# Another interleaving of the same steps in a two-layer attention and mixture-of-experts kernel

### Which function is being tuned?

```python
x = L0_attn_x                                   # (4, 512, 128), float32
xn = _layernorm(x, axis=-1)
x = x + _L0_attn_ref(xn, ...) + _L0_ffn_ref(xn, ...)   # causal attention; LN, causal attention, LN, router, 8 experts of 4*128
xn = _layernorm(x, axis=-1)
x = x + _L1_attn_ref(xn, ...) + _L1_ffn_ref(xn, ...)   # full attention; router, 8 experts, 128 hidden
return x
```

### What was edited?

Only the string `SCORE` is another. It has the same letters, each as many times, so the steps, the instructions of each and the order within each chain stay; where the chains stand against each other and which bank a step writes are new from the ninth mark to the last. The 20 rows of the string are cut here to the first two and the last two.

```diff
@@ -99,26 +99,26 @@
 SCORE = """
-AAAAAAAA6A6A0AAAAKKAKA1A6M2M4M0M2M4M0M2M4M0A6T4M2M0M4M2A6AS0KS4M2S0AAM4M0T6M2S4AVM0S4A6AS2M0M4S2AKKVM0S2T6M4M0S2M4S2
-VVM0M2AS4S0VAS4AS2M0VM4T6S0LM2AS4VVS0S4HM2VM0S4S2VS0AM4VT6M2AVS0S4VM2S0M4VS0M2VS4M0A6M2S4VT0A6S4S2M0M4A6AHS2S0S4AM2K
...
-S2VS0HM4S2J6S0S4M2VS0M2S4VM0S2M4VS0M2VHT6S4M0S2F6S4M0S2VHS4M0M2VS4HM0VS2M4S0M2S4M0VS2M4HT6HS0VS2M4M0VM2S4VS0M4VS2M0S
-4H6S2S0VT6S4S2G6VHS0GG6VGGS4S2S0VJ6S4S2VS0S4VS2J6VVJ6G2HI0HI4G6J0HJ6HJ1J0HJ6H1G
+AAAAAAAA6A6A0AAKAAAKA1KM2M4M0M2M4M0M2M4M0T6M2A4M0M2M4S0A6S2S0A4S2KM0T6M2AS4VAAM0M2VS4M0KAVM2M4M0S2A6M4S2M0AKM2VS4T6M
+0S4AM2S4M0AVS2M4M0S4AM2VT6S0VS4AS2VM0M4M2AS0VS4S0M2S4AVT6S0M2AS4VS0VVS4M0HM2VS4A6M0S2VVM4HT6A2S0S4A6KAM0S2AKAVM4S2S0
...
+J6S0S2VM4S0VM2S4M0VS2M4VM0S2HF6S4M0S2M4VS2M0HI4M2I0T6M4M2VS0M4J6HS2M0S4VS2M4HT6VS0M2S4VHS0M2G6S4VS0M2S4J6S0M2VS4M0VM
+2S4H6S0S2S4VT6VS0GS2G6GGVS4S0S2J6VS4S0VS2S4VS0G6VJ4HVG6I2I0HHHJ6J2J3J6HJ2HJ3H6G
 """
```

More of the change, by code:

```diff
@@ L101 @@
 SCORE = """
-AAAAAAAA6A6A0AAAAKKAKA1A6M2M4M0M2M4M0M2M4M0A6T4M2M0M4M2A6AS0KS4M2S0AAM4M0T6M2S4AVM0S4A6AS2M0M4S2AKKVM0S2T6M4M0S2M4S2
-VVM0M2AS4S0VAS4AS2M0VM4T6S0LM2AS4VVS0S4HM2VM0S4S2VS0AM4VT6M2AVS0S4VM2S0M4VS0M2VS4M0A6M2S4VT0A6S4S2M0M4A6AHS2S0S4AM2K
-VKM0S4M2VAM4S0VVT6M2S0M4KVM2S0M4HS0S2VM0M4S2VT6S0M2VM4M0S2VS4S2M0S4HVM2S0M4S2VHVT6S0HM2M4VM0S2VS4M2VVM0M4S2H6HLS0M2H
-T4A5HS0A6S2HS4M0VM2M4S0A6S2HS0VM4S2VT0HA1AS4S2H6VM4AFM0S2KAVS4S2VVVM4FKS0S2A6VF2M4LLM0LVE2AE4E0F6E2E4FAE0FE2O6KOT2AE
-4O6M0M2M4OAE0O6M2M4S0OVS2M0S4VHO6M2M0S4OE2F6E4M0F6E2E4M0M2O6M4M0M2OAE4E0O6T0S2AM4M0OE2O0OVAS4M2S0O6T0S4S2M0OS4S0VVVF
@@ L107 @@
[L107 to L116, removed]
@@ L117 @@
-M4J6HVS0M4S2VVFS0M4S2J6VKS0HS4M2VF6GKH0S4S2FVI0I4FVF6M2M0VE4HF6T2FG3E0E4VFE2E0M4GM2O6M0S4M2OM0S4E2O6M4S0S2OS4M0M2VE4
-E0O6GOS2M4M0VO6M2M4M0OE2E4E0O6VVHM2M4M0OE2E4HT6E0T6F4G5E2M0M4O6HM2S0HM4OM2M0E4HO6M2M0S4OM2S4F0H1O6M4S2M0OS4FM2S0FVI4
-T6I0F4VF6S2S4F0J1FS2S4J6VKFS2S0M4J6VS2FM4KS0J6S2VKS4M0M2J6M4I0I2T6M4VM0S2J6S4M0VM2S4VM0S4S2J6M0S4VM2S4VS0M4S2T6VS0M4
-S2VS0HM4S2J6S0S4M2VS0M2S4VM0S2M4VS0M2VHT6S4M0S2F6S4M0S2VHS4M0M2VS4HM0VS2M4S0M2S4M0VS2M4HT6HS0VS2M4M0VM2S4VS0M4VS2M0S
-4H6S2S0VT6S4S2G6VHS0GG6VGGS4S2S0VJ6S4S2VS0S4VS2J6VVJ6G2HI0HI4G6J0HJ6HJ1J0HJ6H1G
+AAAAAAAA6A6A0AAKAAAKA1KM2M4M0M2M4M0M2M4M0T6M2A4M0M2M4S0A6S2S0A4S2KM0T6M2AS4VAAM0M2VS4M0KAVM2M4M0S2A6M4S2M0AKM2VS4T6M
@@ new lines @@
+0S4AM2S4M0AVS2M4M0S4AM2VT6S0VS4AS2VM0M4M2AS0VS4S0M2S4AVT6S0M2AS4VS0VVS4M0HM2VS4A6M0S2VVM4HT6A2S0S4A6KAM0S2AKAVM4S2S0
+M2VM4S0HVKS2M4VS0M2S4T6M0M2VS4M0VM2S4M0S2M4VHHT6S0M2VM4S0HS2VM0LS4S2VM4M0S2H6S4M2S0LVVT6M4S2M0LHVS4M2VM0M4VVM2HS0A6S
+4T0M2S0A6S4HM2S0VM4S0A6S2HS0A4VHT6S2AM0VAAHA5S2S0H6VS4KFM2S0FVS4VS0VVS4M2S0F6KVM4M2AM0F6E4E2E0E4FVKFVO6AAS2M0M4OE2T4
+E0E4O6S2M0LM4OS0S2AVE4HAO6M0M2S4OE0VT6M4M2M0VE4O6M2S0M4OS2M0M4VE2E0E4T6F0E2O6M0LS4M2AOM0M4E2VO6M0M2S4OS0F2HM4HO3T6AE
+0OO6S4HS0S2OS4HS0M2VVS4FA6M2FS0S4VVVS0M2S4F6HVS0M2S4F6F0FFFF1KH2FA6KS4S0A3VVFKI4AI0VAF6S2M4M0VF6G4AE2T6A5A6M0HM2FM4V
@@ new lines @@
+FA6VE0E2E4E0O6S2S4M0OM2M0E4O6M2M0S4OS4M2S0VA6M4M0S2VVT6E2E4M0M2O6KVM4M0S2HOM4GS0GKE2F6E0E4VHT6S2M0G6E4M0M2O6M0M4S2OV
+AM0S2S4O6KHM0M2S4OS0M4M2VE0M4M2AO6S0M4S2OS0M4M2AVA6S0M4S2VT6AM0M4HS2T6AVAS0M2S4J6HVS0M2S4J6E0E2VAM4M0M2AO6M4S0S2OAE0
+H6T2VS4S0M2O6AS4S2M0OS4M0HS2VS4M0F6S2VM4M0S2VM4S2VS0M4G6S2VM0KS4M2VM0KKM4S2J6S0M2I4T6FJ0I2T6FVM4M0S2J6VS4M0S2J6S4M2S
+0VHVS4HM2S0VF6M4S2M0VM2HS4F6S4S0M2VVT6VM4M0HS2T6VS4M2S0F6S4S2FM0VM4S2J6S0VS4HM2S0J6S4VS0KM2M4FVFS0M2T6KVM4S0VVKM2M0S
+4H6S2M4S0VGT6M2S4M0VS2M4VS0HM2HVS4A6S0M2S4VT6M0M4S2VS0M2VG6S4M0S2VA6S4M2I0M4A6VS2M0S4VT6VS2S0HM4HAF6VM2S4AAM0VHS4A6S
@@ new lines @@
+2M0S4VHS2A6KS4M0VVM2S4H6S0M4S2VFI0GT6A2VS4S0FA6VM2S4S0VF6S4M2S0VE4E2M0M4VF6HM2S0E4FM0M2HFO6KM0M4S2OHE2E0E4E2GKE0F6VH
+M4S2M0O6T2M4M0S2OVM4S2S0O6HM4M2S0OS4M0M2VJ6M4M0E2HO6T2S4S0M2OM4S2S0VJ6M2S4M0VM4S2VM0M2S4J6E0E4G6T0VS2M0M4O6S0AM2S4OM
+0AM2S4VH6S4M0M2KHVT6E4M0S2J6E0KE4AO6S2M0M4OM0S2KM4VT6E2E0M4M2O6HM0M4S2OS2S0M4VF6S2M0S4VVS2M0M4O6S2S0M4OVS2S0FHFS4VI2
+T6HI0M4M2HF6VVS4M0S2F6T4VS0S2J5VM0S2S4F6VVS0HS2M4J6VS0M4S2KVFT6M0S2FM4H6VM0S2S4VA6HVS0AHM2S4J6J0HS2S4VHG6AS2S0M4VGVT
+6S2M4S0FF6HKM2S4M0VHVVS4S2M0H6VS4M0FS2G6VI4I0VKFF6S2S4M0VF6M0M2E4VVFE0FE2E4E0T6M2M4O6M0M2M4OE0E2O6M4M0S2OF2E4M0M2O6S
@@ L122 @@
+4M0M2OE4E0T6M2M4O6M0M2M4OE0E2O6T2M4S0M2OVGS0M4M2O6S0M4M2OVHS0M4S2VE0VGE2E4HHO6HE0HOO0S2S4F6HOH6FM2S4I0T6I4FVF6S2M0S4
+VF6S0F2S4S0KFJ6VFFKM4M2S0J6S4S0VM2S4VS0M2S4J6S0KM2VM4S0VT6S2M0S4J6S2S0M4VHM2S0M4VS2M0G6S4VS2M0S4J6M2S0VM4S0T6VM2S0M4
+J6S0S2VM4S0VM2S4M0VS2M4VM0S2HF6S4M2S0M4VS2M0HI4M2I0T6M4M2VS0M4J6HS2M0S4VS2M4HT6VS0M2S4VHS0M2G6S4VS0M2S4J6S0M2VS4M0VM
+2S4H6S0S2S4VT6VS0GS2G6GGVS4S0S2J6VS4S0VS2S4VS0G6VJ4HVG6I2I0HHHJ6J2J3J6HJ2HJ3H6G
 """
```

### Where does the old version spend its time?

The page is one execution under the profiler, slowest core; times in us unless marked ns, Lnnn a source line. Parts: engine busy times, 40 slices in busy tenths (PEclk is TensorE's granted clock), DMA queues, the critical chain, the costliest instruction groups (busy, mean ns, idle before and its releaser), DMA issues.

```text
span 715.8 us, 27642 instructions
## 1 busy us (share of the span) xinstructions
PE 686.0 (96%) x12078; PEld 342.8 (48%) x12078; DVE 573.8 (80%) x1127; ACT 509.5 (71%) x632; POOL 196.2 (27%) x461
## 2 busy tenths in 40 slices
PE   4689999999999999999999999999999999999996
PEld 1334344666634555644444545555454665533234
DVE  5999998466798886889998876768986757878966
ACT  7177777555696767687888786767788846679892
POOL 5175546211352220113642000203372101010010
PEclk8699999999999999999999999999999999999999
DMA  5232436300040121012230030012041000030011
GB/s 154 55 92 72 113 111 186 121 3 5 16 114 13 43 67 35 14 36 81 62 108 11 12 94 27 5 50 85 19 113 41 3 4 30 14 90 12 27 28 42
DMA packets 42151, 39.52 MB, mean 55 GB/s; under 512 B 14360, under 2 KB 37328, under 8 KB 41808
## 3 DMA queue, kind: packets, MB, share of 16 engines
q1 hardware_dynamic: 40688, 36.20, 17.8%
q10 hardware_dynamic: 1152, 1.05, 0.6%
q0 software_dynamic: 192, 0.52, 0.3%
HBM read 10.47 MB, written 1.44 MB: 17 GB/s over the span
## 4 chain that ended last, share of the span: by engine, by line
PE 80%; DVE 13%; issue 2%; ACT 2%; DMA 1%; POOL 1%; ACTq 0%; SPq 0%; DVEq 0%; POOLq 0%
PE psum L845 44%; PE psum L944 16%; PE psum L923 9%; PE psum L896 8%; DVE neg_max L548 7%; PE psum L901 1%; ACT k_stack L729 1%; PE psum L861 1%; DVE acc L703 1%; ACT probs L791 1%; DVE part L495 1%; DVE rest L508 1%; POOL part L1062 0%; DMA heads_raw<-head_sums 0%; DVE stats L442 0%
## 5 line engine op out<-in xcount | busy, mean ns | idle before, releaser
L548 DVE TENSOR_REDUCE neg_max<-psum 128x2 f32<-128x1024 f32 (+2 forms) x320 | 345.5, 1112 | 62.3 <-PE psum L896 32.5
L791 ACT ACTIVATE probs<-psum 128x1024 f32<-128x1024 f32 (+1 forms) x320 | 286.8, 939 | 93.2 <-PE psum L923 91.3
L944 PE MATMUL psum<-probs,v_ones 128*32 128x512 f32 (+3 forms) x1536 | 158.3, 496 | 0.1
L815 ACT ACTIVATE probs<-psum,col 128x512 f32<-128x512 f32 x160 | 100.8, 685 | 76.9 <-PE psum L845 76.5
L845 PE MATMUL psum<-ew,probs 128*32 128x128 f32 x4096 | 124.2, 274 | 0.0
L896 PE MATMUL psum<-k_stack,q_stack 64*128 64x512 bf16 (+3 forms) x768 | 113.7, 333 | 7.9 <-DVE neg_max L548 2.9
L1093 POOL TENSOR_SCALAR_AFFINE_SELECT probs<-probs 128x512 f32<-128x512 f32 x128 | 81.9, 647 | 143.7 <-ACT probs L791 142.1
L845 PEld LDWEIGHTS psum<-ew,probs 128*32 128x32 f32 x4096 | 109.5, 110 | 19.2 <-issue 16.8
L845 PE MATMUL psum<-normed_T_a,ew 128*32 128x512 f32 x1024 | 117.7, 593 | 0.2 <-DVE neg_max L548 0.2
L923 PE MATMUL psum<-q_stack,k_stack 64*128 64x512 bf16 (+3 forms) x768 | 109.2, 328 | 4.1 <-DVE neg_max L548 1.3
L703 DVE SCALAR_TENSOR_TENSOR acc<-psum,gate,acc 128x128 f32<-128x128 f32 x256 | 71.9, 343 | 28.7 <-PE psum L845 27.4
(11 more groups left out here) (132 smaller groups left out, 476.3 us busy)
## 6 DMA issues: line engine op xcount, KB each, us to landing
q_stack<-part SPq DMA_DIRECT2D x66, 128.0 KB, 2.5
k_stack<-part SPq DMA_DIRECT2D x66, 128.0 KB, 2.6
heads_raw<-head_sums SPq DMA_DIRECT2D x24, 128.0 KB
heads_inv<-inverses SPq DMA_DIRECT2D x12, 256.0 KB, 3.2
ew<-w_expert_in SPq DMA_DIRECT2D x4, 512.0 KB, 4.5
ew<-w_expert_out SPq DMA_DIRECT2D x4, 512.0 KB, 5.9
q_stack<-k_stack SPq DMA_DIRECT2D x14, 128.0 KB, 2.3
q_stack<-maxT SPq DMA_DIRECT2D x48, 32.0 KB, 1.9
```

Of the source, the lines that this page charges most:

```text
L548: eng.tensor_reduce(neg_max[:, q % 2, :, xs[0]:xs[-1] + 1, i], src, AX_X, ALU.max, negate=True).then_inc(vector_done.sem, 1)
L791: eng.activation(dst, src, ACT.Exp, scale=SCALE).then_inc(probs_ready.sem, 1)
L815: ins = eng.activation(probs[:, order.slot[step[:-1]], 2 * k + f, :], two_banks(step)[:, f, :], ACT.Gelu_apprx_tanh if layer else ACT.Gelu ...
L944: ins = eng.matmul(sum_bank[32 * c:32 * c + V_COLS, q0:TILES * P], v_ones[u][:, j, g // 2 * QH + c, col0:col0 + V_COLS], probs[:, order.sl ...
```

### How long did it take before?

| | |
|---|---|
| time, median of 3 runs | 718.09 us (717.54 to 722.0) |
| the profiled execution's own time | 717.54 us |
| its span in the profile | 715.8 us |
| TensorE matmul (PE) busy | 686.0 us, 96% of the span, 12078 matmuls |
| VectorE (DVE) busy | 573.8 us, 80% |
| ScalarE (ACT) busy | 509.5 us, 71% |
| GpSimd (POOL) busy | 196.2 us, 27% |
| chain that ended last | PE 80%, DVE 13%, issue 2%, ACT 2% |

### What was expected?

The prediction took TensorE to bound the kernel from about 100 to 690 us. It took 1.3 us for the earlier first row maximum from 718.1 us, giving 716.8 us, with a range of 709 to 724 us.

### What happened to the run time?

New time over old: 1.0062, so slower.

The changed kernel takes 723.51 us as the median of 7 runs (721.68 to 724.17), against 718.34 us (717.54 to 722.0) for the kernel of before measured with it: a ratio of 1.0062, with a 95% interval of 1.0044 to 1.0081. It is slower: by 5.2 us from median to median, by 4.5 us as the ratio has it. The profiled execution took 722.89 us, with a span of 721.1 us.

A forecast was written before the change was run, and what follows sets the result against it.

The forecast's parts named there:

- TensorE bounds it, only its waits can move, and they are few: Whole span: 29.8 us without a matmul, so a better order gains at most a few microseconds, under 1%.
- The change adds and removes no instruction.: Whole kernel: the instructions stay the same and only the places where PE waits can move; no size given.
- The first row maximum starts 1.3 us sooner, near 19.6 us.: Near 20 us: no longer behind the second normalization, the maximum needs only the stacks, with 2 us estimated for the last copy's landing.
- VectorE, which paces this stage, moves with it.: Between 20 and 60 us: VectorE, busy with row maxima, passes on the earlier start of about 1.3 us.
- Elsewhere a reshuffle may give or take 2 to 3 us: Rest of the kernel: slots and banks that come free later may shift time either way by 2 to 3 us.
- The unfavourable case: Postponing the second attention's front starves PE later, or added table loads hold exp back: some 6 us; slower by over 1%: 0.14.

### Why the prediction missed the direction

The change gives the same steps another interleaving and other banks. The measured outcome is 723.51 against 718.34 us, ratio 1.0062 (1.0044 to 1.0081). I had forecast 716.8 us, with the most weight on a change within 1%: the change did stay within 1%, and the sign and the sum were wrong.

**The main cause, as far as it is shown.** Two losses add up. The larger in the timed runs comes with ScalarE's table loads. The changed order goes more often from exp to gelu and back, 76 loads of 1.283 us instead of 63. With all gelu tables taken out of both orders (gelu replaced by the identity) the changed order was 1.2 us behind (721.15 against 719.93 us) where it had been 5.2 us behind; by means 3.2 us of the distance went, with an interval of some 1.3 to 5.0 us. That the loads matter is shown; that it is the number of 13 is not, and where they cost the time is open. The other loss is the front: with its first 265 steps alone in the changed order, and no table load added, the kernel took 0.30% more (0.09 to 0.51%), some 2.2 us.

**TensorE bounds it, only its waits can move, and they are few.** This held for the busy time, which stayed (686.5 against 686.0 us), while TensorE's idle time rose from 29.8 to 34.6 us. The few idle microseconds bound what a better order can win. They do not bound what a worse one can lose, and I used them for both. The Trainium skill, "Perfetto Trace Analysis", section "Identifying the Most-Contended Engine", warns that matmul busy time is no good measure of how close a kernel is to its roofline, because matmuls are pipelined. The run with 62 more table loads agrees in part: it took 32 us longer, and 12.6 of these were booked as busy matmul time (698.6 us). Its mean granted clock was 0.977 against 0.984, some 12 us more at half clock, which can make up to 6 of the 12.6 us (an estimate). The matmuls are the same 12078, so busy time grew with waiting and clock and not with work.

**"The change adds and removes no instruction."** Failed, and the larger of the two losses goes with this step. ScalarE loads a table wherever the order changes between functions, so the other string adds 13 loads, 16.7 us of ScalarE's time. They could be counted in the string ahead of any run, and the sum had nothing for them. In the order of before the loads cost nothing that can be measured (719.93 us without 62 of them, ratio 1.0012); with 62 more it lost 32 us. So there is no price per load: most loads of the order of before lie in ScalarE's idle time, and a load that does not fit there is paid by TensorE, through the PSUM banks that the late exp frees. The Trainium skill, "ScalarE: Activation LUTs", section "What ACT_TABLE_LOAD costs", gives 1283 ns for the load and about 1380 ns of drain, about 2.66 us for each switch. The load agrees with this case's 1283 ns. The drain does not show: with two loads in a row, between them (399.10 and 400.38 us) and from the second to the exp (401.68 us), nothing but the loads' 1.28 us and 0.02 us passes.

**The first row maximum starts 1.3 us sooner, near 19.6 us.** Failed. It started 0.13 us sooner, at 20.81 us. The last of its copies was issued from 17.08 to 17.61 us and the maximum started 3.20 us after that, where I had put 2 us for the landing. That copy was issued at 17.09 us before as well, so the wait was never for the normalization alone; two waits ended at almost the same time, and I took one of them away. This term of the sum was 1.3 us and measured 0.13 us.

**"VectorE, which paces this stage, moves with it."** Failed. Postponing the second attention's projections put them at 33.5 us. There VectorE waited 0.96 and 0.68 us for them, while before it waited for neither. This wait hangs on TensorE's clock, though, and not on the order alone: in the trace of the changed order with half the keys left out of some row maxima after 321 us, whose beginning is the same, the full clock came back at 31.8 us instead of 37.0 us, VectorE waited for neither projection, and the first 74 steps were done at 49.3 us, against 51.0 us in the changed kernel and 49.2 to 49.8 us in three traces of the order of before with an equally early clock. With the first 74 steps alone in the changed order the kernel took 0.14% more (-0.10 to +0.37%), which holds zero. What repeats is behind them: from 74 to 265 steps the changed order took 70.9 to 71.6 us in four traces and the other 69.5 to 70.5 us in five. Seen in it are waits of TensorE for row maxima ahead of the scores (1.01 us at 69.38 us and 0.78 us at 104.57 us; before has one of 0.45 us). The forecast had no term for this.

**"Elsewhere a reshuffle may give or take 2 to 3 us", at zero in the sum.** The size was about right (2.2 us behind the front in the traces, 3.2 us with the table loads in the timed runs), and zero was the wrong term: 13 more table loads are work for ScalarE in any order.

**The unfavourable case, 724 us, by a dry TensorE or added table loads.** It came close in its number, and the table loads in it are what was found to matter. Its other half, TensorE running dry behind the postponed projections, did not show as named; the waits of the front lie elsewhere. I gave slower by over 1% a chance of 0.14 and kept 724 us as the edge of the range, yet let no part of it into the forecast itself.

**What stays open.** How much of the loss is the clock: the changed kernel's nine runs have a mean granted clock of 0.982, 58 runs of the kernel of before 0.984. That is some 26.5 us at half clock against 23.2 us, and at most 1.6 us of time (estimates from the two clocks). Whether the order makes the clock return later is not shown; it was late in four of the five traces that begin with the changed order and in two of the five that begin as before. The split into 2.7 us for the front and 2.2 us behind it is of single traces: between executions with the same first 265 steps the mark moves by 2.4 to 2.6 us, and with the same later steps in the same order the stretch from 265 to 1,324 steps took 569.9 us in one trace and 572.4 us in another. The timed runs give 2.2 us for the front alone and 3.2 to 4.0 us for the table loads, each good to a microsecond or two, which is more than the 5.2 us to be told. Which of the loads cost the time isn't shown: with and without them the changed order's TensorE steps drift apart in many steps of 0.1 us between 333 and 640 us, with larger ones at 333 us (0.6 us), 482 us (0.23 us) and 541 us (0.6 us), and between 321 and 452 us most of the loss stays without them. That VectorE's bunched row maxima make the loss of 350 to 385 us, where 23 stand instead of 17, is refuted: with 8.9 us of VectorE's work taken out of these 35 us TensorE was no faster.

### What carries over to other kernels?

Before an order is judged by what it may win, count what it adds for sure: every change between functions of different tables can be counted in the schedule, and the idle time of the bound engine limits the gain and not the loss. Taking a wait away gains only up to the next wait behind it, so look for the second-latest input (here a copy, 0.13 us behind). Before a difference of 1 us near the start is put down to the order, compare when TensorE's full clock came back in both traces, and take more than one trace. To find a loss between two schedules, compare them at marks where both have done the same set of steps, and cut only there: splices at places where three or four steps differed cost 4 to 5 us of their own.

### What did the runs show of the hardware?

- Table loads cost nothing or half a microsecond each in the same kernel: 62 loads removed, no change (ratio 1.0012, 0.9995 to 1.0030); 62 added next to those there, +32 us.
- VectorE at 34.24 of 35 us busy did not pace TensorE; with 25.36 us of VectorE's work TensorE was busy for 34.67 us of the stretch instead of 34.58 us.
- The same front ends sooner or later with TensorE's clock. With the first 74 steps in the changed order they were done at 49.3 us in the trace where the full clock came back at 31.8 us, and at 51.0 to 51.5 us in the four where it came back at 37.0 to 38.0 us; the first row maximum started at 20.6 to 20.9 us in all five.
- TensorE pays for a change between its kinds of step. In the changed kernel two score matmuls of 384 columns hold it for 0.17 us when a row maximum (bf16, 64 rows) follows and for 0.27 us when values (float32, column tiles) follow:

```profile
353.56 0.34 PE L923 MATMUL psum<-q_stack,k_stack 64*128 64x384 bf16 x2
353.83 0.64 PE L944 MATMUL psum<-probs,v_ones 128*32 128x256 f32 x8
354.40 0.34 PE L923 MATMUL psum<-q_stack,k_stack 64*128 64x384 bf16 x2
354.57 0.27 PE L896 MATMUL psum<-k_stack,q_stack 64*128 64x256 bf16 x2
```

  The Trainium skill, "TensorEngine Tiling (Array Packing)", section "Key Properties", says that changing the tiling mode drains TensorE; the 0.10 us here agree with a cost of that kind. The changed order has 504 such changes and the other 488. At 0.10 us the 16 more could cost up to 1.6 us (an estimate), where the sum over neighbours at their median cost has 0.1 us; no run separates them.
